# Retention stage: heads taken in fours across both array halves, heads copied by ScalarE, group root on GpSimd

## The chip, the cores and the metric

The kernel runs on one core of one Trainium2 chip. The time is that of the device in microseconds (us), as the median of several executions. The core has TensorE (PE in the rows, its weight loads PEld), VectorE (DVE), ScalarE (ACT), GpSimd (POOL) and SyncE (SP, which issues the transfers). They run side by side and wait for one another through counters (semaphores). TensorE writes to PSUM (8 banks of 512 numbers in each of 128 partitions); VectorE and ScalarE read PSUM, GpSimd does not in this kernel.

## What is computed

Input x is [8, 256, 256] (batch, token, feature). Six residual steps follow each other; only the fifth is changed here, a retention with 16 heads of 16 features:

```python
x = x + 0.5 * _L0_ffn_ref(_layernorm(x), ...)      # ffn 0
x = x + _L0_attn_ref(_layernorm(x), ...)           # project 0, attend, output 0
x = x + 0.5 * _L0_ffn_ref(_layernorm(x), ...)      # ffn 1
x = x + 0.5 * _L1_ffn_ref(_layernorm(x), ...)      # gate 0
x = x + _L1_attn_ref(_layernorm(x), ...)           # project 1, retain, output 1
x = x + 0.5 * _L1_ffn_ref(_layernorm(x), ...)      # gate 1

def _L1_attn_ref(x, w_qkv, w_g, w_proj, gn_weight, gn_bias):
    q, k, v = jnp.split(x @ w_qkv, 3, axis=-1)
    q = _xpos(q, offset=0); k = _xpos(k, offset=0)
    ...
    scores = jnp.einsum('bhtd,bhsd->bhts', q, k) * D ** (-0.5)
    scores = scores * mask[None]                   # causal, with a decay by head
    y = jnp.einsum('bhts,bhsd->bhtd', scores, v)
    ...
    yn = (yg - mu) / jnp.sqrt(var + EPS)           # over the 16 features of a head
    yn = yn.reshape(B * T, C) * gn_weight[None] + gn_bias[None]
    out = jax.nn.silu(x @ w_g) * yn
    return out @ w_proj
```

## The kernel before, in words

The stages of `SCHEDULE` run one after the other, each in a loop over the 8 batches. Every engine has its own program, written by hand in a fixed order; nothing reorders it, and the waits on semaphores (`wait_ge`) are all that ties the engines together. `step(b, p)` is what an engine does in round b, p being the buffer of the two.

In the retention (`retain` of each engine) a batch has 256 tokens in two tiles of 128, and its 16 heads are taken in four quarters q of four heads. Queries and keys of all heads lie in `stack`: of 8 pairs, partitions 0 to 63 hold 8 heads and partitions 64 to 127 the other 8. The decay is already in them, so that only the causal mask is left.

- TensorE, for each quarter: `scores_T` (L715) makes the transposed scores. Of the four blocks of keys by tokens one lies wholly above the diagonal and is left out, so 3 x 4 = 12 matmuls of 64x128 by 128 columns go to three PSUM banks. All four heads of a quarter lie in the same half of the partitions. `weigh` (L615, in `values`) multiplies them with the values, 8 matmuls, into bank 6. `turn_heads` (L591) transposes the result of a whole batch in two halves j, into bank 7.
- VectorE: `mask` (L1390) multiplies the two diagonal blocks by the mask on their way out of PSUM, two for each quarter. `keep_heads` (L1396) copies the transposed heads to `yc`. `variance` (L1401, L1403) sums the squares, and `refine` (L1411 to L1425) makes the reciprocal root with a correction step, in pieces between the masks of the round after.
- ScalarE: `past` (L976) copies the block that needs no mask. `keep_heads` (L926) empties bank 6 into `oT`, one copy for each quarter; the next `weigh` waits for it. `square` (L981) and `root_of_variance` (L985) are the rest of the group norm, its mean having been taken out of the weights beforehand.
- GpSimd: `augment` (L1651) copies the values of the next batch to `vaug`, and `gating` (L1696 to L1702) makes out of `yc`, two batches behind, the four products and sums with root, weight, bias and gate, into `vout`.

Then `output` fetches `vout` (VectorE, `fetch`, L1331), transposes it, multiplies it with `wproj` (L767) and adds it to x; then `gate` begins (L789). Only one buffer pair of `yc` is there, so heads of batch b can be kept when the gating of batch b - 2 is done. Elsewhere in the kernel GpSimd makes the roots of the layer norms by a power of -0.5 (`root`, L1581), for two numbers in each partition.

## Time and profile before

| | us |
|---|---|
| median of 3 runs (lowest, highest) | 642.45 (640.23, 642.52) |
| the profiled execution | 639.21 |
| its span | 637.4 |

| in the span | busy us | share |
|---|---|---|
| TensorE, matmul | 535.6 | 84% |
| VectorE | 490.5 | 77% |
| ScalarE | 336.8 | 53% |
| GpSimd | 219.6 | 34% |

The busy shares are averages over ten stages with different limits. The times of the parts below are those of the profiled execution, counted from the start of its span; its time is 1.8 us longer than the span.

### The profile page before, as it was taken

Reading aid. Unit: us, or ns where it says so; the run is one execution under the profiler, and the core shown is the slowest. Engines: PE = TensorE matmul, PEld = TensorE weight load, DVE = VectorE, ACT = ScalarE, POOL = GpSimd, SP = SyncE. Lnnn points to the kernel's source line nnn. Section 1 sums busy time; section 2 is a strip of 40 time slices with the busy share of each in tenths; the row PEclk is TensorE's granted clock in tenths of the full one; section 3 lists DMA queues with packets and bytes.
Section 4 is the critical chain, followed back from the end, with each engine's and each line's share of the span. In section 5 each row is a group of like instructions: output and inputs, shape, how many; then the busy total and the mean of one; then the engine's idle time right before and its main releaser. Section 6 shows DMA issues by size and latency. Waiting matters only on the chain.

```text
span 637.4 us, 12990 instructions
## 1 busy us (share of the span) xinstructions
PE 535.6 (84%) x4504; PEld 387.6 (61%) x4504; DVE 490.5 (77%) x1117; ACT 336.8 (53%) x556; POOL 219.6 (34%) x218
## 2 busy tenths in 40 slices
PE   1689997995899998995998988869997988788882
PEld 1478786772444444484887855558884655576551
DVE  3988868898888888147789689956654899857995
ACT  4567743341777777725776345434434565523452
POOL 2232513235300000002224177513422366643772
PEclk9799999897899999999999999989995999999997
DMA  8600002466100000004000011104655000010222
GB/s 290 218 2 1 1 21 68 106 158 174 27 1 3 1 2 2 6 0 173 1 0 2 1 34 43 41 17 111 153 135 131 4 1 2 3 40 9 75 91 90
DMA packets 41841, 35.61 MB, mean 56 GB/s; under 512 B 3392, under 2 KB 38592, under 8 KB 41792
## 3 DMA queue, kind: packets, MB, share of 16 engines
q1 hardware_dynamic: 40256, 30.75, 17.0%
q0 software_dynamic: 1536, 4.20, 2.3%
q8 instruction: 32, 0.52, 0.3%
q14 instruction: 17, 0.14, 0.1%
HBM read 16.06 MB, written 2.10 MB: 28 GB/s over the span
## 4 chain that ended last, share of the span: by engine, by line
PE 52%; DVE 26%; issue 12%; ACT 3%; DMA 2%; POOL 2%; DVEq 1%; SPq 1%; ACTq 0%; POOLq 0%
PE ps L615 7%; PE ps L487 7%; PE ps L541 7%; PE ps L473 7%; PE ps L550 5%; PE ps L767 4%; PE ps L518 4%; DVE found L1484 3%; PE ps L443 2%; DVE top L1476 2%; PE ps L591 2%; DVE mx L1285 2%; PE ps L715 2%; PE ps L645 2%; DVE work L1390 1%
## 5 line engine op out<-in xcount | busy, mean ns | idle before, releaser
L1581 POOL TENSOR_TENSOR rstd<-ve,powers 128x2 f32<-128x2 f32 x48 | 37.9, 790 | 229.2 <-DVE ve L1194 228.2
L1285 DVE TENSOR_REDUCE mx<-ps 128x2 f32<-128x512 f32 x128 | 82.3, 684 | 7.9 <-PE ps L518 6.4
L939 ACT ACTIVATE work<-ps,small 128x1024 f32<-128x1024 f32 x64 | 71.0, 1115 | 21.2 <-PE ps L652 20.4
L615 PE MATMUL ps<-work,vaug 128*32 128x256 f32 (+1 forms) x1024 | 71.3, 376 | 11.8 <-DVE vouts L1363 7.1
L473 PE MATMUL ps<-late 128*128 128x256 f16 x512 | 64.7, 289 | 17.1 <-DVE late L1222 10.7
L473 PEld LDWEIGHTS ps<-late 128*128 128x128 f16 x512 | 51.7, 103 | 28.8 <-issue 19.3
L845 ACT ACTIVATE stacks<-ps,b1s 128x256 f32<-128x256 f32 x128 | 51.6, 468 | 30.1 <-PE ps L473 29.6
L541 PE MATMUL ps<-turned_x,wqk 128*128 128x256 f32 x256 | 63.9, 396 | 0.0
L487 PE MATMUL ps<-late,stacks 128*128 128x256 f16 x512 | 60.7, 273 | 1.6 <-DVE stacks L1231 1.6
L1231 DVE SCALAR_TENSOR_TENSOR stacks<-stacks,small 128x1024 f16<-128x1024 f32 x32 | 48.9, 1529 | 14.6 <-ACT stacks L853 14.5
L443 PE MATMUL ps<-ident,turned_x 128*128 128x128 f32 x192 | 30.3, 281 | 32.7 <-DVE turned_x L1202 17.5
L518 PE MATMUL ps<-stacks 64*128 64x256 f16 x256 | 46.4, 289 | 10.6 <-DVE mx L1285 6.2
L487 PEld LDWEIGHTS ps<-late,stacks 128*128 128x128 f16 x512 | 49.9, 98 | 7.8 <-issue 1.1
L541 PEld LDWEIGHTS ps<-turned_x,wqk 128*128 128x128 f32 x256 | 48.9, 197 | 7.6 <-issue 1.4
L1390 DVE TENSOR_TENSOR work<-ps,mT 128x512 f32<-128x512 f32 x64 | 41.9, 677 | 13.1 <-PE ps L715 12.9
L645 PE MATMUL ps<-stacks 64*128 64x256 f16 x256 | 48.5, 278 | 0.0
L652 PE MATMUL ps<-mT,late 64*128 64x256 bf16 x256 | 48.1, 275 | 0.0
L615 PEld LDWEIGHTS ps<-work,vaug 128*32 128x32 f32 x1024 | 25.0, 112 | 37.7 <-issue 23.8
L443 PEld LDWEIGHTS ps<-ident,turned_x 128*128 128x128 f32 x192 | 22.2, 142 | 42.2 <-issue 14.5
L1633 POOL TENSOR_TENSOR ropes<-turn,ropes 128x1024 f16<-128x1024 f32 x16 | 34.1, 2130 | 35.2 <-ACT ropes L887 35.2
L1044 ACT ACTIVATE work<-ps 128x626 f32<-128x626 f32 x32 | 22.1, 691 | 43.6 <-PE ps L793 42.5
L1732 POOL DMA_INDIRECT work<-in_rows,safe x32 | 33.7, 1052 | 28.8 <-issue 23.9
(138 smaller groups left out, 1125.3 us busy)
## 6 DMA issues: line engine op xcount, KB each, us to landing
stacks<-ropes SPq DMA_DIRECT2D x128, 128.0 KB, 2.8
table<-in_c_tables SPq DMA_DIRECT2D x4, 512.0 KB, 7.5
out_x<-x SPq DMA_DIRECT2D x8, 256.0 KB, 2.2
x<-in_L_attn_x SPq DMA_DIRECT2D x1, 1792.0 KB, 12.5
wqkv<-in_L_attn_w_qkv SPq DMA_DIRECT2D x2, 768.0 KB, 6.8
stacks<-in_w1T SPq DMA_DIRECT2D x1, 1024.0 KB, 4.9
stacks<-in_w2T SPq DMA_DIRECT2D x1, 1024.0 KB, 7.0
vouts<-in_gatewT SPq DMA_DIRECT2D x1, 626.0 KB, 7.4
```

The costliest lines, as they stand in the source:

```text
L443: m = nc.tensor.transpose(tr_bank[:, k, j * P:(j + 1) * P], xn[:, p, j, k * P:(k + 1) * P], ident[:])
L473: m = nc.tensor.matmul(bank(1 + q, 2, T)[:, f2, :], w1q[:, k, ft * P:(ft + 1) * P], xx[:, p, k, :], start=(i == 0), stop=(i == 2 * KT - 1))
L487: m = nc.tensor.matmul(bank(5 + p, TT, D)[:, j, :], hx[:, p, ft, j * P:(j + 1) * P], w2q[:, ft, :], start=(ft == 0 and hx is hh), stop=(ft ...
L518: m = nc.tensor.matmul(bank(base + e, 2, T)[:, i, :], stack[rows, b, pair, 0, j * P:(j + 1) * P], stack[rows, b, pair, 1, :], start=True, ...
L541: m = nc.tensor.matmul(bank(1 + 2 * p + which, KT, T)[:, c, :], wqk[:, k, which, c, :], xT[:, p, k, :], start=(k == 0), stop=(k == KT - 1))
L615: m = nc.tensor.matmul(to[32 * g:32 * g + 32, cols], vaug[:, p, j, h, :], rhs, start=(j == 0), stop=(j == TT - 1), tile_position=(0, 32 * g))
L645: nc.tensor.matmul(bank(2 + 2 * j + e, 2, T)[:, s, :], stack[rows, b, 2 * q + s, 1, j * P:(j + 1) * P], stack[rows, b, 2 * q + s, 0, :], s ...
L845: m = nc.scalar.activation(hf[:, p, ft, :], bank(1 + q, 2, T)[:, f2, :], ACT.Gelu, bias=b1s[:, ft:ft + 1], scale=1.0 / XN_SCALE)
L939: nc.scalar.activation(probs[:, q % 2, j], ps[:, 2 + 2 * j:4 + 2 * j, :].rearrange("p a (b n) -> p (a b) n", b=2), ACT.Exp, scale=sc(S_SCA ...
L1231: V.scalar_tensor_tensor(out=hl[:, p, fs, :], in0=hf[:, p, fs, :], scalar=sc(H_SCALE), in1=hh[:, p, fs, :], op0=ALU.mult, op1=ALU.subtract ...
L1285: V.tensor_reduce(mx[:, p, j, 8 * e + pair:8 * e + pair + 2], bank(base + e, 2, T), AX.X, ALU.max).then_inc(max_done, 1)
L1390: V.tensor_tensor(probs[:, q % 2, j, :, 0:P], bank(3 * (q % 2) + 2 * j, 4, P), causal.unsqueeze(1).to_broadcast([P, 4, P]), ALU.mult).then ...
```

## The change

The heads of a quarter are now two from each half of the partitions (e = 0, 1), as they already were in the attention stage. Their scores come in two blocks of four matmuls: the first of the keys of tile 0 with all 256 tokens (`first_keys`, two banks), the second of the keys of tile 1 with the tokens of tile 1 (`last_keys`, half of each of banks 4 and 5). The second block stands behind a weighing in TensorE's program and waits for the masks of the quarter before. So that the features come out in the same places, the gate weights, the projection and the two vectors of the group norm are loaded in the new order of heads, in more and smaller transfers. ScalarE copies the transposed heads (`heads`), and its copy of the unmasked scores (`past`) waits for the first mask. It no longer makes a root; the square takes the factor 1/16 with it. VectorE is left with masks and sums of squares. GpSimd adds the epsilon and takes the power of -0.5 of 32 numbers in each partition (`group_root`), ahead of the gating.

The diff, cut to its core:

```diff
-        gvar, gve, groot, ginv, gfix = (part(table, 6144 + 128 * i, [TT, H]) for i in range(5))
-        grstd = part(table, 6144 + 128 * 5, [2, TT, H])
+        gvar, grstd = (part(table, 6144 + 256 * i, [2, TT, H]) for i in range(2))
+        epsilon, group_powers = (sb(n, [P, TT, H]) for n in ("epsilon", "group_powers"))
...
+        def first_keys(q):
+            return ps[:, 2 * (q % 2):2 * (q % 2) + 2, :].rearrange("p e (s t) -> p (e s) t", s=2)
+        def last_keys(q):
+            return ps[:, 4:6, 256 * (q % 2):256 * (q % 2) + 256].rearrange("p e (s t) -> p e s t", s=2)
...
+                wproj_d = a[f"L{r}_attn_w_proj"].rearrange("(e k q w) n -> e q w k n", e=2, k=KT, q=2)
+                for e in range(2):
+                    for q in range(2):
+                        sp.dma_start(wproj[64 * q + 32 * e:64 * q + 32 * e + 32], wproj_d[e, q]).then_inc(in_wproj, 16)
...
-            sp.dma_start(wg[:], a["L1_attn_w_g"].rearrange("(k p) n -> p k n", p=P)).then_inc(in_wg, 16)
+            wg_d = a["L1_attn_w_g"].rearrange("(k p) (e q w) -> e k p q w", p=P, e=2, q=QUADS)
+            for e in range(2):
+                for k in range(KT):
+                    sp.dma_start(wg[:, k].rearrange("p (q e w) -> p e q w", q=QUADS, e=2)[:, e], wg_d[e, k]).then_inc(in_wg, 16)
...
-                        h = 8 * (g // 2) + 2 * q + g % 2 if r == 0 else 4 * q + g
+                        h = 8 * (g // 2) + 2 * q + g % 2
...
-                def scores_T(b, p, q):
-                    for i, (kj, tj) in enumerate(((0, 0), (0, 1), (1, 1))):
-                        if i == 0:
-                            wait(pe, masked, b * 8 + (2 * q - 2))
-                            wait(pe, copied, b * 4 + (q - 1))
-                        for g in range(4):
-                            rows, pair = slice(64 * (q // 2), 64 * (q // 2) + 64), 4 * (q % 2) + g
-                            m = nc.tensor.matmul(bank(3 * (q % 2) + i, 4, P)[:, g, :],
-                                                 stack[rows, b, pair, 1, kj * P:(kj + 1) * P],
-                                                 stack[rows, b, pair, 0, tj * P:(tj + 1) * P], start=True, stop=True)
-                        m.then_inc(rs_done, 1)
+                def scores(b, q, second):
+                    if second:
+                        wait(pe, masked, b * 8 + 2 * q)
+                    else:
+                        wait(pe, masked, b * 8 + (2 * q - 2))
+                        wait(pe, copied, b * 4 + (q - 1))
+                    for s in range(2):
+                        for e in range(2):
+                            rows, pair = slice(64 * e, 64 * e + 64), 2 * q + s
+                            if second:
+                                to, keys, tokens = last_keys(q)[:, e, s, :], slice(P, T), slice(P, T)
+                            else:
+                                to, keys, tokens = bank(2 * (q % 2) + e, 2, T)[:, s, :], slice(0, P), slice(0, T)
+                            m = nc.tensor.matmul(to, stack[rows, b, pair, 1, keys], stack[rows, b, pair, 0, tokens], start=True, stop=True)
+                    m.then_inc(rs_done, 1)
...
-                        scores_T(b, p, 0)
-                    if preceding(b):
-                        weigh(b - 1, 1 - p, 3)
-                    if not present(b):
-                        turn_out(0, 0, 1)
-                    if present(b):
-                        scores_T(b, p, 1)
-                    if preceding(b):
-                        turn_heads(b - 1, 1 - p, 1, 0)
-                    if present(b):
-                        weigh(b, p, 0)
-                        scores_T(b, p, 2)
-                    if preceding(b):
-                        turn_heads(b - 1, 1 - p, 1, 1)
-                    if present(b):
-                        weigh(b, p, 1)
-                        scores_T(b, p, 3)
-                        weigh(b, p, 2)
+                    for q in range(QUADS):
+                        if present(b):
+                            scores(b, q, False)
+                        if q >= 2 and present(b):
+                            weigh(b, p, q - 2)
+                        elif q < 2 and preceding(b):
+                            weigh(b - 1, 1 - p, q + 2)
+                        if not present(b) and q == 1:
+                            turn_out(0, 0, 1)
+                        if q >= 2 and preceding(b):
+                            turn_heads(b - 1, 1 - p, 1, q - 2)
+                        if present(b):
+                            scores(b, q, True)
...
             def retain():
                 def past(b, q):
-                    act.wait_ge(rs_done, b * 12 + (3 * q + 2))
+                    act.wait_ge(masked, b * 8 + (2 * q + 1))
                     act.wait_ge(pv_done, b * QUADS + (NB * QUADS + q - 1))
-                    nc.scalar.activation(probs[:, q % 2, 0, :, P:T], bank(3 * (q % 2) + 1, 4, P), ACT.Copy).then_inc(copied, 1)
+                    nc.scalar.activation(probs[:, q % 2, 0, :, P:T], first_keys(q)[:, :, P:T], ACT.Copy).then_inc(copied, 1)
+                def heads(b, p, j):
+                    if j == 0:
+                        wait(act, gated, b - 1)
+                    act.wait_ge(o_turned, b * 2 + (2 * NB + j + 1) + START)
+                    nc.scalar.activation(yc[:, p, j], bank(7, H, 32)[:, :, 0:HD], ACT.Copy).then_inc(heads_kept, 1)
                 def square(b, p, j):
                     act.wait_ge(heads_kept, b * 2 + (j + 1) + START)
-                    nc.scalar.activation(ysq[:, j], yc[:, p, j], ACT.Square).then_inc(squared, 1)
+                    wait(act, variance_step, b * 2 + (j - 1))
+                    nc.scalar.activation(ysq[:, j], yc[:, p, j], ACT.Square, scale=HD ** -0.5).then_inc(squared, 1)
...
                 def step(b, p, h):
+                    if preceding(b):
+                        keep_heads(b - 1, 1 - p, 2, 1)
                     if present(b):
                         past(b, 0)
                     if preceding(b):
...
                     if present(b):
                         past(b, 1)
                         keep_heads(b, p, 0, 1)
-                    if present(b):
                         past(b, 2)
                     if preceding(b):
+                        heads(b - 1, 1 - p, 0)
                         square(b - 1, 1 - p, 0)
                     if present(b):
                         keep_heads(b, p, 1, 1)
                         past(b, 3)
+                    if preceding(b):
+                        heads(b - 1, 1 - p, 1)
                     if not present(b):
                         first_keep_out(1)
                     if preceding(b):
                         square(b - 1, 1 - p, 1)
-                    if present(b):
-                        keep_heads(b, p, 2, 1)
-                    if preceding(b):
-                        root_of_variance(b - 1)
-                nc.scalar.activation(sc(29), ident[:, 0:1], ACT.Sqrt)
...
-                    dve.wait_ge(rs_done, b * 12 + (3 * q + 2 * j + 1))
+                    dve.wait_ge(rs_done, b * 8 + (2 * q + j + 1))
                     if j == 0:
                         dve.wait_ge(pv_done, b * QUADS + (NB * QUADS + q - 1))
-                    V.tensor_tensor(probs[:, q % 2, j, :, 0:P], bank(3 * (q % 2) + 2 * j, 4, P),
-                                    causal.unsqueeze(1).to_broadcast([P, 4, P]), ALU.mult).then_inc(masked, 1)
-                def keep_heads(b, p, j):
-                    dve.wait_ge(o_turned, b * 2 + (2 * NB + j + 1) + START)
-                    V.tensor_copy(yc[:, p, j], bank(7, H, 32)[:, :, 0:HD]).then_inc(heads_kept, 1)
-                def variance(b):
-                    for j in range(TT):
-                        dve.wait_ge(squared, b * 2 + (j + 1))
-                        V.tensor_reduce(gvar[:, j], ysq[:, j], AX.X, ALU.add).then_inc(variance_step, 1)
-                    dve.wait_ge(variance_step, b * 3 + 2)
-                    V.tensor_scalar(gve, gvar, 1.0 / HD, LN_EPS, ALU.mult, ALU.add).then_inc(variance_step, 1)
-                def refine(b, p, part_of):
...
                     else:
-                        wait_apart(dve, gated, b)
-                        dve.wait_ge(root_step, b * 4 + 4)
-                        V.tensor_tensor(grstd[:, p], ginv, gfix, ALU.mult).then_inc(group_rstd_ready, 1)
+                        V.tensor_tensor(probs[:, q % 2, 1, :, 0:P].rearrange("p (e s) t -> p e s t", e=2), last_keys(q),
+                                        causal.unsqueeze(1).unsqueeze(1).to_broadcast([P, 2, 2, P]), ALU.mult).then_inc(masked, 1)
+                def variance(b, p, j):
+                    dve.wait_ge(squared, b * 2 + (j + 1))
+                    if j == 0:
+                        wait(dve, group_rstd_ready, b - 1)
+                    V.tensor_reduce(gvar[:, p, j], ysq[:, j], AX.X, ALU.add).then_inc(variance_step, 1)
...
-                    for i in range(4):
+                    for q in range(QUADS):
                         if present(b):
-                            mask(b, i // 2, i % 2)
-                        if two_back:
-                            refine(b - 2, p, i)
-                    if two_back:
-                        refine(b - 2, p, 4)
+                            mask(b, q, 0)
+                            mask(b, q, 1)
+                        if two_back and q == 0:
+                            variance(b - 2, p, 1)
                     if preceding(b) and present(b - 1):
-                        keep_heads(b - 1, 1 - p, 0)
-                    if present(b):
-                        mask(b, 2, 0)
-                        mask(b, 2, 1)
-                    if preceding(b) and present(b - 1):
-                        keep_heads(b - 1, 1 - p, 1)
-                    if present(b):
-                        mask(b, 3, 0)
-                        mask(b, 3, 1)
-                    if preceding(b) and present(b - 1):
-                        variance(b - 1)
+                        variance(b - 1, 1 - p, 0)
...
+                def group_root(b, p):
+                    pool.wait_ge(variance_step, b * 2 + 2 + START)
+                    wait(pool, gate_step, b * 3)
+                    G.tensor_tensor(grstd[:, p], gvar[:, p], epsilon[:], ALU.add).then_inc(root_step, 1)
+                    pool.wait_ge(root_step, b + 1)
+                    G.tensor_tensor(grstd[:, p], grstd[:, p], group_powers[:], ALU.pow).then_inc(group_rstd_ready, 1)
...
+                        group_root(b - 2, p)
                         gating(b - 2, p)
...
+            G.memset(epsilon[:], LN_EPS).then_inc(setup_pool, 1)
+            G.memset(group_powers[:], -0.5).then_inc(setup_pool, 1)
```

TensorE in the retention, before, one piece of a round: `ps<-stacks` are scores, `ps<-work,vaug` is a weighing, `ps<-ident,turned_x` transposes of finished heads; `copied` counts ScalarE's copies, `masked` VectorE's masks, `o_kept` the copies out of bank 6.

```order
L715 MATMUL ps<-stacks 128x128 [waits copied,masked]
L715 MATMUL ps<-stacks 128x128 x11
L591 MATMUL ps<-ident,turned_x 128x128 [waits heads_kept,o_kept]
L591 MATMUL ps<-ident,turned_x 128x128 x3
L615 MATMUL ps<-work,vaug 32x256 [waits vaug_ready,o_kept,copied,masked]
L615 MATMUL ps<-work,vaug 32x256 x3
L615 MATMUL ps<-work,vaug 32x128 x4
L715 MATMUL ps<-stacks 128x128 [waits copied,masked]
L715 MATMUL ps<-stacks 128x128 x11
L591 MATMUL ps<-ident,turned_x 128x128 [waits heads_kept,o_kept]
L591 MATMUL ps<-ident,turned_x 128x128 x3
```

And in the changed kernel, where scores, weighing and transposes meet:

```order
L731 MATMUL ps<-stacks 128x256 [waits copied,masked]
L731 MATMUL ps<-stacks 128x256 x3
L625 MATMUL ps<-work,vaug 32x256 [waits vaug_ready,o_kept,copied,masked]
L625 MATMUL ps<-work,vaug 32x256 x3
L625 MATMUL ps<-work,vaug 32x128 x4
L601 MATMUL ps<-ident,turned_x 128x128 [waits o_kept]
L601 MATMUL ps<-ident,turned_x 128x128 x3
L731 MATMUL ps<-stacks 128x128 [waits masked]
L731 MATMUL ps<-stacks 128x128 x3
L731 MATMUL ps<-stacks 128x256 [waits copied,masked]
L731 MATMUL ps<-stacks 128x256 x3
```

Twelve score matmuls between two weighings have become two blocks of four, of which the second stands behind the transposes, with a wait for the masks of its own.

VectorE in a round of the retention, before, from a first mask on:

```order
L1390 TENSOR_TENSOR work<-ps,mT 128x4x128 [waits pv_done]
L1416 REGISTER_ALU
L1417 TENSOR_TENSOR table<-table 128x32 [waits root_step]
L1387 REGISTER_ALU
L1390 TENSOR_TENSOR work<-ps,mT 128x4x128 [waits rs_done]
L1419 REGISTER_ALU
L1420 TENSOR_SCALAR table<-table 128x32 [waits root_step]
L1424 REGISTER_ALU [waits gated]
L1425 TENSOR_TENSOR table<-table 128x32 [waits root_step]
L1395 ISA
L1396 COPY table<-ps 128x256 [waits o_turned]
```

In the changed kernel:

```order
L1403 ISA [waits rs_done]
L1405 TENSOR_TENSOR work<-ps,mT 128x4x128 [waits pv_done]
L1401 REGISTER_ALU
L1408 TENSOR_TENSOR work<-ps,mT 128x4x128 [waits rs_done]
L1413 ISA
L1416 TENSOR_REDUCE table<-table 128x16 [waits squared]
L1401 REGISTER_ALU
L1403 REGISTER_ALU [waits rs_done]
L1405 TENSOR_TENSOR work<-ps,mT 128x4x128 [waits pv_done]
L1401 REGISTER_ALU
L1408 TENSOR_TENSOR work<-ps,mT 128x4x128 [waits rs_done]
```

Between the masks stand no more root steps and copies of heads (L1411 to L1425, L1396), one sum of squares (L1416) is left.

GpSimd, before, one batch: the copy of values and the gating.

```order
L1651 COPY vaug<-vouts 128x32x16
L1695 REGISTER_ALU
L1696 TENSOR_TENSOR table<-table 128x512 [waits group_rstd_ready]
L1697 ISA
L1698 TENSOR_TENSOR table<-table,gns 128x512 [waits gate_step]
L1699 REGISTER_ALU
L1700 TENSOR_TENSOR table<-table,gns 128x512 [waits gate_step]
L290 REGISTER_ALU
L1702 ISA [waits gate_step]
L1702 TENSOR_TENSOR vouts<-table,late 128x512
```

In the changed kernel:

```order
L1631 COPY vaug<-vouts 128x32x16
L1686 ISA
L298 REGISTER_ALU [waits variance_step]
L1688 TENSOR_TENSOR table<-table,epsilon 128x32 [waits gate_step]
L1689 REGISTER_ALU
L1690 TENSOR_TENSOR table<-table,group_powers 128x32 [waits root_step]
L1676 TENSOR_TENSOR table<-table 128x512 [waits group_rstd_ready]
L1677 REGISTER_ALU
L1678 TENSOR_TENSOR table<-table,gns 128x512 [waits gate_step]
L1679 REGISTER_ALU
L1680 TENSOR_TENSOR table<-table,gns 128x512 [waits gate_step]
L298 REGISTER_ALU
```

Ahead of the gating stand the addition (L1688) and the power (L1690) of 128x32 numbers, each waiting for the one before; the gating waits for the power.

## Rows read from the trace of the kernel before

**Rows 1.** Windows view, four batches: length; busy of PE, PEld, DVE, ACT, POOL; clock.
```profile
504.21:538.35 34.14, 29.86 (x481) 20.58 (x479) 31.81 (x74) 19.35 (x45) 21.84 (x20) 1.00 0.01 2
```

**Rows 2.** Groups of that stretch: line, engine, operation | busy us, mean ns | idle before.
```profile
L1390 DVE TENSOR_TENSOR work<-ps,mT 128x512 f32<-128x512 f32 x32 | 20.9, 674 | 2.1 <-PE ps L715 2.0
...
L976 ACT ACTIVATE work<-ps 128x512 f32<-128x512 f32 x16 | 9.6, 598 | 1.2 <-PE ps L715 0.6
L926 ACT ACTIVATE turned_x<-ps,small 128x256 f32<-128x256 f32 x17 | 8.0, 473 | 9.1 <-PE ps L615 8.8
...
L1698 POOL TENSOR_TENSOR table<-table,gns 128x512 f32<-128x512 f32 x4 | 5.1, 1279 | 0.3
...
L1403 DVE TENSOR_SCALAR table<-table 128x32 f32<-128x32 f32 x4 | 4.1, 1022 | 0.1
...
L1396 DVE COPY table<-ps 128x256 f32<-128x256 f32 x8 | 3.3, 418 | 0.0
L981 ACT ACTIVATE table<-table 128x256 f32<-128x256 f32 x8 | 3.3, 408 | 0.0
L1401 DVE TENSOR_REDUCE table<-table 128x16 f32<-128x256 f32 x8 | 2.9, 408 | 0.0
L1651 POOL COPY vaug<-vouts 128x512 f32 (+1 forms) x4 | 2.4, 611 | 0.1
L1411 DVE RECIPROCAL table<-table 128x32 f32<-128x32 f32 x4 | 1.3, 335 | 0.0
...
L1420 DVE TENSOR_SCALAR table<-table 128x32 f32<-128x32 f32 x4 | 0.6, 162 | 0.0
```

**Rows 3.** Instructions in time order, same stretch: start us, duration us, engine, line [idle].
```profile
515.60 0.86 PE L615 MATMUL ps<-work,vaug 128*32 128x256 f32 x16
...
516.39 0.84 PE L715 MATMUL ps<-stacks 64*128 64x128 f16 x12
516.52 0.47 ACT L926 ACTIVATE turned_x<-ps,small 128x256 f32<-128x256 f32 x1
...
517.16 0.86 PE L615 MATMUL ps<-work,vaug 128*32 128x256 f32 x16
...
519.48 0.66 PE L591 MATMUL ps<-ident,turned_x 128*128 128x128 f32 x4 [0.69 <-ACT turned_x L926]
...
525.48 1.27 POOL L1702 TENSOR_TENSOR vouts<-table,late 128x512 f32 x1 [0.26 <-POOL table L1700]
...
525.69 1.10 DVE L1403 TENSOR_SCALAR table<-table 128x32 f32<-128x32 f32 x1
```

**Rows 4.** The same windows view over the stage's start, with the granted clock (PEclk).
```profile
478.00:482.00 4.00, 0.68 (x13) 0.51 (x10) 2.77 (x5) 3.51 (x5) 2.46 (x2) 0.63 0.77 197
482.00:496.00 14.00, 13.53 (x132) 8.55 (x132) 5.96 (x9) 4.28 (x8) 1.39 (x3) 0.50 0.38 93
```

**Rows 5.** Instructions in time order on TensorE, attention stage, where array halves alternate.
```profile
200.16 0.28 PE L518 MATMUL ps<-stacks 64*128 64x256 f16 x1
200.17 0.28 PE L645 MATMUL ps<-stacks 64*128 64x256 f16 x1
200.28 0.27 PE L518 MATMUL ps<-stacks 64*128 64x256 f16 x1
```

**Rows 6.** Instructions in time order: the gating's first and last, and what follows.
```profile
504.38 1.06 POOL L1696 TENSOR_TENSOR table<-table 128x512 f32<-128x512 f32 x1 [1.91 <-DVE table L1425]
...
508.42 1.27 POOL L1702 TENSOR_TENSOR vouts<-table,late 128x512 f32 x1 [0.26 <-POOL table L1700]
...
563.70 1.27 POOL L1702 TENSOR_TENSOR vouts<-table,late 128x512 f32<-128x512 f32 x1
...
569.66 0.42 DVE L1331 COPY turned_x<-vouts 128x512 f32<-128x512 f32 x1
...
577.83 1.29 PE L789 MATMUL ps<-late,turned_x 128*128 128x313 f32 x4 [0.83 <-issue]
```

**Rows 7.** All instructions of line L1581, GpSimd's power: duration ns min/median/max, first and last start.
```profile
L1581 POOL TENSOR_TENSOR rstd<-ve,powers x48: 683/700/1791, 8.9 to 614.6; 128x2 f32<-128x2 f32 x48
```

42 lines of the change are left out of this document (14 added, 28 removed).

## The prediction

> **What bounds the kernel now.** The change touches one stage, the retention (477.2 to about 556 us), and two loads ahead of it. I read first the busy time of the engines in four whole batches of that stage [rows 1]: in 34.14 us VectorE is busy 31.81 us and TensorE 29.86, ScalarE only 19.35 and GpSimd 21.84. So a batch takes 34.14 / 4 = 8.53 us, and VectorE fills 93% of it. The groups of the same stretch [rows 2] say with what: 8 masks a batch at 0.674 (5.39 us), two copies of heads at 0.418, two sums at 0.408, a scale-and-add L1403 at 1.022, a reciprocal at 0.335 and four small steps like L1420 at about 0.17. That is 5.39 + 0.84 + 0.82 + 1.02 + 0.34 + 0.68 = 9.1 us of records, which overlap a little. TensorE has 7.5 us [rows 3]: four blocks of 12 score matmuls, 516.39 to 517.16 = 0.77 each, four blocks of weighing, 515.60 to 516.39 = 0.79 each, and two of transposes at about 0.6. The two engines are nearly even, and each waits for the other only briefly. Before that, batches 0 and 1 are slower for another reason: TensorE pauses for the value copy of GpSimd, and after this pause its granted clock is 0.50, the lower level (1.2 GHz), from 482 to 496 us [rows 4]; in this stretch it is busy 13.5 of 14 us and sets the pace.
>
> **Score matmuls (TensorE).** 12 matmuls of 128 columns become 4 of 256 and 4 of 128, the same 1536 columns, but now alternating between array rows 0 to 63 and 64 to 127. Whether halves overlap is to be seen in the attention stage, which already alternates [rows 5]: two matmuls of 256 columns start 0.01 us apart, the next pair 0.12 later. So 256-column pairs cost 0.11: the first block 2 x 0.11 = 0.22, the second 2 x 0.055 = 0.11, together 0.33 in place of 0.77. That takes 4 x 0.44 = 1.8 us off a batch of TensorE: 7.5 becomes 5.7. At worst nothing overlaps and 0.7 stays. The two blocks no longer stand together: the second is put behind a weighing and now waits for the masks of the quarter before. Behind it in TensorE's queue stands the next quarter's first block, and the mask of VectorE waits for both.
>
> **VectorE.** It loses the copies (0.84), L1403 (1.02), the reciprocal (0.34) and four small steps (0.68): 2.9 us a batch. Left are 8 masks and 2 sums, 5.39 + 0.82 = 6.2 us. The masks now read over two banks; the same 512 elements, so I keep 0.674 (a row over two banks in one read isn't in the stretch; 0.80 as the bad end would put 1.0 us back).
>
> **ScalarE.** Four copies of scores at 0.598, four of values at 0.473, two squares at 0.408, and new, two copies of heads of 256 elements out of PSUM, at 0.41 to 0.47 by these rows: 2.39 + 1.89 + 0.82 + 0.88 = 6.0 us. The small root disappears, and its table load with it. This engine was idle 43% of the time [rows 1], but now stands in series: each weighing waits until ScalarE has emptied the one bank of the last. From [rows 3]: weighing 0.86, 0.06 to the copy, copy 0.47, and as much again back, 1.45 us. The scores' copies also wait for a mask first. Two quarters of a batch run at this 1.45, two carry a transpose as well (0.22 + 0.79 + 0.6 + 0.11 = 1.72), which is 6.3 us; with copies of scores and heads in the way of it, somewhat more: **6.9 us a batch**, between 6.3 and 7.6.
>
> **TensorE's side of the sum.** Batches 2 to 7 gain 8.5 - 6.9 = 1.6 each, 9.6 us. Batches 0 and 1 run at the lower clock, where scores cost double: about six quarters gain 2 x 0.44 = 0.9 each but give some back to the pace of the copies, 3.5 us. At the end the root's steps leave VectorE's queue, 1 us. Together **14 us**, 9 to 17.
>
> **GpSimd, the term that decides.** Now a batch costs it a copy of values at 0.611 and four gating steps [rows 2, 6]: 504.38 to 508.42, and 1.27 for the last, 5.31 us. New are an addition of 128x32 and a power of 128x32. For the addition the 512-element rows give 32/512 of 1.28 plus a start, 0.15. For the power there is only one row: **0.700 us for two elements** in each partition [rows 7]. Below, it can't be less than 0.70 for 32. Above, if all of it were by element, 16 x 0.70 = 11.2; with 0.10 of it fixed, 0.10 + 16 x 0.60 = 9.7. I take **1.5**: the row is nearest to the lower end if most of it is the call; an ordinary element costs 1.28/512 = 2.5 ns, and 30 more at ten times that add 0.75. The gating works two batches behind, in a chain of its own: the sum of squares, root, four steps, next batch. It begins at 504.38 now; batches 0 and 1 are over about 4 us earlier, so at about 500. A link is 5.31 + 0.15 + power + two hand-overs of 0.07 = 5.6 + power, and four of the eight have a copy between (0.67). The whole chain ends at 500 + 8 x 5.6 + 4 x 0.67 + 8 x power = **547.5 + 8 x power**. Two wait for it. ScalarE's copy of heads needs the buffer of two batches before, with its squares, the next copy of values and the next copy of scores queued behind, and TensorE's weighing behind those; at a link of 7.1 to 7.8 against batches of 6.9 the slack of more than a batch is used up only at the end, so I leave this out up to a power of 2. The other is the last fetch of VectorE, L1331 at 569.66, from which the gate stage follows at 577.83 [rows 6], 8.2 us on. Now the gating ends 4.7 us before that fetch. With the change the gate stage starts at the later of 577.8 - 14 = 563.8 (TensorE's side) and 555.7 + 8 x power. The two cross at a power of 1.0; at 1.5 the gate stage starts at 567.7, **10 us earlier**. At 2.8 nothing is left of the gain, and beyond it each us of power costs eight.
>
> Part of this moves from VectorE to GpSimd. In [rows 2] L1403 takes 1.02 us and L1420, of the same size, 0.16; the first begins while a gating step of GpSimd runs and ends with it [rows 3]. The Trainium skill (Perfetto Trace Analysis, Optimizing Scalar/DVE Operations) says that VectorE and GpSimd share a port, so that moving work from one to the other may not help. By that rule the 1.02 is a wait for the port; it leaves with the step, and masks and sums, which keep 0.674 and 0.408 beside running gating, would lose nothing. The sum stays as it is.
>
> **At no cost.** The weights of gate and projection and the two vectors now come in 4 + 4 + 4 loads in place of 4, the gate's and the vectors' in smaller pieces. These two are issued in the first feed-forward stage and needed only in the second projection and the retention; the projection's are issued ahead of the second feed-forward stage and needed after the retention. In SP's queue they stand ahead of a wait for a whole stage, which covers them; without it a load more would stand between SP and the first stack fill, which TensorE needs. Two small fills at the start lie under GpSimd's wait for its first statistics.
>
> **Rivals.** *The power is nearly all call* (up to 1.0 us): TensorE's side sets the end, 14 us gain, 628. For it: no other GpSimd row shows a cost by element above 2.5 ns. *The power is a chain of steps for each element* (slower): 0.6 us for two columns is 0.3 each. From 2.8 on this ends above the old time. At half that rate, 0.4 + 32 x 0.15 = 5.2, the gate stage would start at 555.7 + 41.6 = 597.3, 19.5 us later: 662. At the full rate, 9.7, it is 633.3, 55.5 later: 698. For it: two elements at 2.5 ns would be 5 ns, and the row has 700; something in it is large, and nothing shows that it is paid once. *The halves don't overlap, or the second block's wait for the masks takes the place of the work removed*: 0.7 a quarter stays on TensorE, the gain falls to some 3 us, 639. Against it stands [rows 5].
>
> **How the numbers follow.** The profiled execution took 639.2 us, the median is 642.4, so I count from the median: 642.4 - 10 = **632.4**. Chances: forecast (power 1.0 to 2.4) 0.33; nearly all call 0.22; power 2.4 to 3.2, where the sum is within 3.2 us of zero, 0.06, and no overlap 0.03; by element from 3.2 to 6 (up to 26 us slower, 668) 0.19, above 6 0.17. Faster by over 0.5% (3.2 us, about what can be told from no change) 0.55, within 0.09, slower 0.36. The range goes from 625 (3 in 100 below: copies at their best) to 668, which leaves out the 0.17 above: 0.2 in all. The forecast's own range is 626 to 639.
>
> **What would show it.** The row of the power with 32 elements: 0.7 to 2.4 for the forecast. Batches of 6.9 us; score blocks of 0.33; VectorE busy under 90% in the stage, with masks and sums alone; ScalarE near 6 us a batch; gating of the last batch ending about 560, the gate stage starting about 568. Wrong would be: GpSimd busy throughout and ScalarE's copies of heads waiting for it; masks over 0.75; score blocks still of 0.7; a clock that falls again within the stage.

## The result, and the profile after

The kernel after takes **659.75 us** (median of 4 runs, 657.35 to 661.48), the kernel before 641.34 beside it: a ratio of **1.0295** (95% interval 1.0238 to 1.0353), 18 us slower. The forecast was 632.4, on the other side. The time lies inside the range, at the rival in which the power is paid by element; "5.2 us, 662" was its example.

The page of the kernel after: engines, then the chain that ended last, by engine and by line.

```profile
PE 537.3 (82%) x4376; PEld 379.6 (58%) x4376; DVE 473.2 (72%) x1053; ACT 341.2 (52%) x562; POOL 265.2 (40%) x236
...
PE 45%; DVE 21%; POOL 14%; issue 12%; ACT 3%; DMA 2%; DVEq 1%; SPq 1%; POOLq 0%; ACTq 0%
POOL table L1690 7%; PE ps L551 7%; PE ps L497 6%; PE ps L483 6%; PE ps L625 6%; PE ps L560 5%; PE ps L528 4%; DVE found L1464 3%; PE ps L776 3%; PE ps L453 2%; DVE mx L1299 2%; DVE top L1456 2%; POOL table L1680 2%; PE ps L655 2%; POOL table L1678 2%
```

One line, L1690, the power of 128x32, holds 7% of the chain. The groups of the retention and what follows it (477 to 600 us; busy us, mean ns | idle before) give its price, and the rows that answer to [rows 2]:

```profile
L1690 POOL TENSOR_TENSOR table<-table,group_powers 128x32 f32<-128x32 f32 x8 | 43.5, 5439 | 0.6
...
L1405 DVE TENSOR_TENSOR work<-ps,mT 128x512 f32<-128x512 f32 x32 | 22.1, 691 | 13.9 <-PE ps L625 13.7
L1408 DVE TENSOR_TENSOR work<-ps,mT 128x512 f32<-128x512 f32 x32 | 21.9, 685 | 19.0 <-PE ps L731 18.5
...
L601 PE MATMUL ps<-ident,turned_x 128*128 128x128 f32 x64 | 12.6, 330 | 19.9 <-ACT table L992 19.8
L1680 POOL TENSOR_TENSOR table<-table,gns 128x512 f32<-128x512 f32 x8 | 10.2, 1276 | 0.6
...
L992 ACT ACTIVATE table<-ps 128x256 f32<-128x256 f32 x16 | 6.1, 382 | 20.5 <-POOL vouts L1682 19.6 <-PE ps L601 0.8
```

The power costs **5.44 us**, eight times. The gating groups hardly wait, while VectorE (L1408), ScalarE (L992) and TensorE (L601) each wait 19 us and more in a single group. The gating works through the batches one after the other, and each batch is one link of GpSimd's chain. The timeline of GpSimd over one link (start, us, line) shows gaps of under 0.1 us between the instructions:

```profile
521.45 1.26 POOL L1682 TENSOR_TENSOR vouts<-table,late 128x512 f32 x1 [0.24 <-POOL table L1680]
522.66 0.61 POOL L1631 COPY vaug<-vouts 128x512 f32 x1
523.23 0.25 POOL L1688 TENSOR_TENSOR table<-table,epsilon 128x32 f32<-128x32 f32 x1
523.56 5.44 POOL L1690 TENSOR_TENSOR table<-table,group_powers 128x32 f32<-128x32 f32 x1
529.08 1.06 POOL L1676 TENSOR_TENSOR table<-table 128x512 f32<-128x512 f32 x1
530.21 1.29 POOL L1678 TENSOR_TENSOR table<-table,gns 128x512 f32<-128x512 f32 x1
531.58 1.26 POOL L1680 TENSOR_TENSOR table<-table,gns 128x512 f32<-128x512 f32 x1
533.09 1.26 POOL L1682 TENSOR_TENSOR vouts<-table,late 128x512 f32 x1 [0.24 <-POOL table L1680]
534.29 0.61 POOL L1631 COPY vaug<-vouts 128x512 f32 x1
```

A link is 534.29 - 522.66 = 11.63 us. So it goes on from 499.95, the first addition, to the end of the last gating. The end of the chain, in the timeline of all engines:

```profile
579.86 5.44 POOL L1690 TENSOR_TENSOR table<-table,group_powers 128x32 f32<-128x32 f32 x1
...
589.25 1.26 POOL L1682 TENSOR_TENSOR vouts<-table,late 128x512 f32<-128x512 f32 x1
...
590.55 0.43 DVE L1345 COPY turned_x<-vouts 128x512 f32<-128x512 f32 x1 [5.96 <-POOL vouts L1682]
...
598.25 1.29 PE L798 MATMUL ps<-late,turned_x 128*128 128x313 f32 x4 [0.83 <-issue]
```

The last fetch (L1345, which answers to L1331 in [rows 6]) waited 5.96 us for the gating; from it the gate stage follows 7.7 us on, at 598.25 against 577.83. TensorE has time to spare, and the granted clock of these stretches is lower (windows: length; busy of PE, PEld, DVE, ACT, POOL; clock):

```profile
511.00:523.00 12.00, 7.70 (x104) 3.97 (x104) 5.99 (x10) 5.73 (x13) 11.45 (x9) 0.86 0.01 1
523.00:535.00 12.00, 7.72 (x105) 4.23 (x105) 5.91 (x10) 5.97 (x14) 11.45 (x9) 0.79 0.00 0
...
558.00:569.00 11.00, 6.26 (x48) 3.70 (x49) 2.02 (x5) 3.42 (x9) 10.54 (x7) 0.50 0.00 0
```

Against [rows 1] TensorE's busy time fell from 29.86 of 34.14 us (clock 1.00) to 7.7 of 12 (0.86 and 0.79).

### The profile page after: what moved, and what is told of

Its sections match the earlier page's. It is cut to its first block, busy times and chain, and to the rows that moved or that the text cites. A ratio compares the mean times of both kernels' runs of the same rounds, so it can differ in the third digit from the quotient of the medians.

```text
span 657.8 us, 12708 instructions
## 1 busy us (share of the span) xinstructions
PE 537.3 (82%) x4376; PEld 379.6 (58%) x4376; DVE 473.2 (72%) x1053; ACT 341.2 (52%) x562; POOL 265.2 (40%) x236
## 4 chain that ended last, share of the span: by engine, by line
PE 45%; DVE 21%; POOL 14%; issue 12%; ACT 3%; DMA 2%; DVEq 1%; SPq 1%; POOLq 0%; ACTq 0%
POOL table L1690 7%; PE ps L551 7%; PE ps L497 6%; PE ps L483 6%; PE ps L625 6%; PE ps L560 5%; PE ps L528 4%; DVE found L1464 3%; PE ps L776 3%; PE ps L453 2%; DVE mx L1299 2%; DVE top L1456 2%; POOL table L1680 2%; PE ps L655 2%; POOL table L1678 2%
## 5 line engine op out<-in xcount | busy, mean ns | idle before, releaser
L625 PE MATMUL ps<-work,vaug 128*32 128x256 f32 (+1 forms) x1024 | 74.9, 392 | 13.0 <-DVE vouts L1377 7.1
L854 ACT ACTIVATE stacks<-ps,b1s 128x256 f32<-128x256 f32 x128 | 51.8, 469 | 31.2 <-PE ps L483 30.6
L625 PEld LDWEIGHTS ps<-work,vaug 128*32 128x32 f32 x1024 | 26.9, 116 | 44.2 <-issue 33.4
L1631 POOL COPY vaug<-vouts 128x512 f32 (+1 forms) x16 | 9.7, 613 | 89.9 <-PE ps L625 89.9
```

What stands on the lines that cost most here:

```text
L625: m = nc.tensor.matmul(to[32 * g:32 * g + 32, cols], vaug[:, p, j, h, :], rhs, start=(j == 0), stop=(j == TT - 1), tile_position=(0, 32 * g))
L854: m = nc.scalar.activation(hf[:, p, ft, :], bank(1 + q, 2, T)[:, f2, :], ACT.Gelu, bias=b1s[:, ft:ft + 1], scale=1.0 / XN_SCALE)
```

## The experiments

**Theory**: the power is paid by element, and GpSimd's chain of eight links sets the end, while the rest of the change gives the forecast 14 us. **Rivals**: the power is long because of its place; the loss comes from the lower clock or from ScalarE waiting for the gating; the new places of scores and heads give nothing.

The kernel before took 642.0, 636.7 and 638.1 us beside the three sets of runs, so the table gives ratios, and from the traces a batch (the distance of GpSimd's value copies), the start of the gate stage, and the stretch from the first score block to it. The kernels with a product, or with fewer columns of power, leave the group root out in whole or in part.

| kernel | median us | ratio to before | batch us | gate stage at | scores to gate stage |
|---|---|---|---|---|---|
| before [rows 1, 6] | | 1 | 8.53 | 577.8 | 100.7 |
| before, in the trace of the ladder below | | | 8.53 | 577.4 | 96.2 |
| after, power of 32 columns | 659.75 | 1.0295 [1.0238, 1.0353] | 11.63 | 598.3 | 118.3 |
| power of 16 | 639.22 | 0.9939 [0.9899, 0.9979] | 9.13 | 579.5 | 98.3 |
| power of 8 | 632.57 | 0.9904 [0.9871, 0.9938] | 7.87 | 571.7 | 91.0 |
| a product, no power | 625.66 | 0.9768 [0.9720, 0.9816] | 7.00 | 564.3 | 87.7 |
| the same once more | 626.84 | 0.9832 [0.9792, 0.9872] | 6.99 | 565.2 | 85.0 |
| product, heads in one half | 628.90 | 0.9886 [0.9842, 0.9929] | 7.32 | 567.5 | 88.0 |
| the same once more | 629.58 | 0.9869 [0.9829, 0.9909] | 7.32 | 570.0 | 89.2 |
| product, heads on VectorE | 628.82 | 0.9873 [0.9850, 0.9895] | 7.37 | 567.8 | 87.4 |
| before with the power alone | 665.29 | 1.0425 [1.0360, 1.0489] | 11.6 | 605.8 | 124.4 |
| before with a product alone | 630.11 | 0.9893 [0.9842, 0.9944] | 7.36 | 568.5 | 90.8 |
| after, root on VectorE | 638.44 | 0.9956 [0.9937, 0.9975] | 8.30 | 575.4 | 96.4 |
| after, root on three engines | **626.83** | **0.9845 [0.9813, 0.9877]** | 7.1 | 565.7 | 85.6 |

The last two columns differ between executions of one program: 0.4 and 4.5 us for the kernel before, 0.9 and 2.7 us for the product. The first two batches make much of that: in the two traces of before the granted clock from 477 to 502 us is 0.66 and 0.86, and the first two distances between value copies are 10.95 and 9.30 us in one, 8.18 and 7.63 in the other.

**The price by width**, apart from the stage.

```diff
+                for width in (1, 2, 4, 8, 16, 32, 64):
+                    for op in (ALU.pow, ALU.add):
+                        G.tensor_tensor(ladder_out[:, 0:width], ladder_in[:, 0:width], ladder_power[:, 0:width], op).then_inc(setup_pool, 1)
```

> The kernel before, with a ladder appended to GpSimd's program behind the attention stage: power and addition of 128 x 1, 2, 4, 8, 16, 32 and 64 numbers, each waiting for the one before; the results are used by nobody. Theory (the power is paid by element): the two rows known are 0.70 us for 2 columns and 5.44 for 32, a line through them is 0.158 us a column, so 1.0 for 4, 1.65 for 8, 2.9 for 16, 5.4 for 32 and 10.5 for 64; the additions stay at 0.2 to 0.4 us. Rival (what made 5.44 in the changed kernel is its place: another engine at the same memory, or the data): 32 columns alone, with a constant as data, take 0.7 to 2 us.

The view of the ladder's line, short windows around single powers (ns: min/median/max):

```profile
L1688 POOL TENSOR_TENSOR ladder_out<-ladder_in,ladder_power x1: 578/578/578, 247.0 to 247.0; 128x1 f32<-128x1 f32 x1
L1688 POOL TENSOR_TENSOR ladder_out<-ladder_in,ladder_power x1: 708/708/708, 247.9 to 247.9; 128x2 f32<-128x2 f32 x1
L1688 POOL TENSOR_TENSOR ladder_out<-ladder_in,ladder_power x1: 1005/1005/1005, 248.9 to 248.9; 128x4 f32<-128x4 f32 x1
L1688 POOL TENSOR_TENSOR ladder_out<-ladder_in,ladder_power x1: 1637/1637/1637, 250.3 to 250.3; 128x8 f32<-128x8 f32 x1
L1688 POOL TENSOR_TENSOR ladder_out<-ladder_in,ladder_power x1: 2899/2899/2899, 252.3 to 252.3; 128x16 f32<-128x16 f32 x1
L1688 POOL TENSOR_TENSOR ladder_out<-ladder_in,ladder_power x1: 5433/5433/5433, 255.6 to 255.6; 128x32 f32<-128x32 f32 x1
L1688 POOL TENSOR_TENSOR ladder_out<-ladder_in,ladder_power x1: 10667/10667/10667, 261.4 to 261.4; 128x64 f32<-128x64 f32 x1
```

From 16 to 32 columns (5433 - 2899) / 16 = 158 ns a column, and 2899 - 16 x 158 = 0.37 us remain as a call. This line gives 0.53 for one column and 10.5 for 64, against 0.58 and 10.67 in the rows. With a constant as data and in another stage, 32 columns cost the same 5.43: its place and the data are not the cause. An addition of 4 columns took 0.20 us.

**The power at 0, 8 and 16 columns**, in the changed kernel.

```diff
-                    G.tensor_tensor(grstd[:, p], grstd[:, p], group_powers[:], ALU.pow).then_inc(group_rstd_ready, 1)
+                    G.tensor_tensor(grstd[:, p], grstd[:, p], group_powers[:], ALU.mult).then_inc(group_rstd_ready, 1)
```

(`grstd[:, p, 0, 0:8]` and `grstd[:, p, 0]` with the power left in, for 8 and 16 columns.)

> The changed kernel with the power replaced by a product of the same shape, so that the group root is left out and everything else stays. Theory (GpSimd's chain of eight links is what bounds the stage, and the halves, the masks and the heads on ScalarE give what was forecast): the product costs 0.25 us in place of 5.44, the chain ends 8 x 5.2 = 41.5 us earlier, at 549, long before TensorE's side; the gate stage starts near 564 and the time is 641.3 - 14 = 627, between 624 and 632. Rival 1 (the new places of scores and heads cost as much as they give, so that the loss is not the power's alone): 638 or more. Rival 2 (the clock of 0.8 in the stage is a cost of its own): batches stay above 8 us and the clock in the stage stays near 0.8.

> The changed kernel with a product in place of the power (the group root left out) once more, beside the next two on one chip: again 0.977 of the kernel before, batches of 7.0 us, 87.7 us from the first score block to the gate stage.

> The changed kernel with the power on only 16 of the 32 columns, so that half of the roots are left out. Theory (price by element, times eight links): the power takes 2.9 us, the chain ends 8 x 2.53 = 20 us earlier, near 570, the gate stage starts near 578 as in the kernel before, and the time is 659.8 - 20 = 639.5, from 637 to 643. Rival (the price is for the call, or the loss comes from the lower clock and from ScalarE's copies of heads that wait): the power stays at 5, or the time stays at 650 or more.

> The changed kernel with the power on 8 of the 32 columns, so that three quarters of the roots are left out. Its price alone is 1.64 us, near the 1.5 that the prediction took. Theory (the prediction failed by that price only): GpSimd's chain ends near 547.5 + 0.8 + 8 x 1.64 = 561.4, the gate stage starts near 569.6, and the time is 631 to 633, 0.984 to 0.989 of before. Rival (the price is not the only failed term, since ScalarE waits for the gating at this price too): 636 or more.

Without the power the loss is gone, and a gain of the forecast's 14 us is there (16.3 and 11.3 us between the medians of the two sets). The batch is 7.0, the clock 1.00, and GpSimd's last gating is over before the last fetch (timeline of all engines, product in place of power):

```profile
549.07 1.27 POOL L1682 TENSOR_TENSOR vouts<-table,late 128x512 f32<-128x512 f32 x1
...
556.08 0.42 DVE L1345 COPY turned_x<-vouts 128x512 f32<-128x512 f32 x1
...
564.26 1.03 PE L798 MATMUL ps<-late,turned_x 128*128 128x313 f32 x3 [0.83 <-issue]
```

The forecast had 563.8 for TensorE's side. From 16 to 32 columns the price rises by 2.53 us and the stretch by 20.0: 7.9 us for each us of price, the eight links. A lower clock or ScalarE's waits, if they had a cost of their own here, would come on top of it, and there is no room for that.

From 8 to 16 columns it is another path. The price rises by 1.26 us (1.65 to 2.91) and the stretch by 7.3: six links, not eight. In the timeline of all engines at 8 columns, ScalarE's copy of the last batch's heads waits 3.00 us for the sixth gating, TensorE's transposes wait for the copy, and the whole output stage follows; the last fetch waits for nothing of GpSimd, which is done 2.1 us before it:

```profile
545.44 1.26 POOL L1682 TENSOR_TENSOR vouts<-table,late 128x512 f32<-128x512 f32 x1
...
546.74 0.38 ACT L992 ACTIVATE table<-ps 128x256 f32<-128x256 f32 x1 [3.00 <-POOL vouts L1682]
...
547.27 0.70 PE L601 MATMUL ps<-ident,turned_x 128*128 128x128 f32 x4 [2.81 <-ACT table L992]
...
560.13 1.28 POOL L1682 TENSOR_TENSOR vouts<-table,late 128x512 f32<-128x512 f32 x1
...
563.51 0.42 DVE L1345 COPY turned_x<-vouts 128x512 f32<-128x512 f32 x1
```

The gate stage starts 25.0 us after this sixth gating (546.70 to 571.69), and at 16 columns 24.9 after it (554.65 to 579.54). So three paths end the stage: TensorE's side, six links and 25 us, and eight links and 8 us. The last two meet where two links and 8 us make 25, near the 2.9 of 16 columns. My expectation for 8 columns had only the first and the third: it put the gate stage at 569.6 and the ratio at 0.984 to 0.989, and 571.7 and 0.9904 came out (the time, put at 631 to 633, was met).

**Each part alone, and each part undone.** The power alone is the kernel before with root steps and `Sqrt` removed and the addition and power on GpSimd added (L1688 and L1690 in the kernel after); the product alone is that with `ALU.mult`. Halves and heads were undone in the changed kernel with a product:

```diff
-                            rows, pair = slice(64 * e, 64 * e + 64), 2 * q + s
+                            rows, pair = slice(64 * (q // 2), 64 * (q // 2) + 64), 4 * (q % 2) + 2 * e + s
```
```diff
-                    nc.scalar.activation(yc[:, p, j], bank(7, H, 32)[:, :, 0:HD], ACT.Copy).then_inc(heads_kept, 1)
+                    V.tensor_copy(yc[:, p, j], bank(7, H, 32)[:, :, 0:HD]).then_inc(heads_kept, 1)
```

> The kernel before with one part of the change alone: the group root by GpSimd's addition and power. Scores, heads and their order stay as they were. Theory (GpSimd's chain alone sets the end): a link is 5.31 + 0.25 + 5.44 and the hand-overs, 11.0 us, with a copy in four of the eight; from a start near 501 the chain ends at 501 + 88 + 3 = 592, the gate stage starts near 600 against 577.8, and the time is 641 + 22 = 663, from 659 to 667. Rival (the loss needs the new places of heads and scores as well, by which ScalarE waits for the gating): 641 to 655.

> The kernel before with its root steps gone from VectorE and ScalarE and a product of 128x32 on GpSimd in their place (the group root is left out); scores and heads as before. Theory (TensorE needs the halves for the rest of the gain): VectorE falls from 9.1 to 7.1 us a batch, but TensorE keeps its 7.5, so that batches take 7.7 to 8.0 us in place of 8.5; with the tail's 1 us that is 4 to 6 us: 635 to 638 against 641 before. Rival (the relief of VectorE is the whole gain): batches of 7.0 to 7.3, within 2 us of the changed kernel without its power.

> The changed kernel with the power replaced by a product (the group root left out), and the four heads of a quarter taken from the same half of the array again, in the same number of matmuls with the same columns; the heads land in another place than they should. Theory (the two halves overlap, so that a block costs half): a quarter's scores take 0.65 to 0.7 us in place of 0.33, TensorE has some 1.4 us a batch more; of this about 1 us a batch reaches the end, and the time is 625.7 + 8 = 634, from 630 to 638. Rival (the gain of the 14 us comes from VectorE's relief alone, and the halves are off the path): 625 to 628.

> As the run before it (product in place of the power, root left out), with the four heads of a quarter in one half of the array (they land in another place). The earlier run showed batches of 7.3 us, 0.3 more. Theory (the halves are worth 0.3 us a batch here, since TensorE waits for ScalarE and VectorE anyway): 2 to 3 us slower than the run before it. Rival (the halves are worth the 7 us that the ratios of two different chips seem to show): 5 us or more.

> The changed kernel with the power replaced by a product (the group root left out), and the two copies of heads given back to VectorE, after the masks of the third and fourth quarter. Theory: VectorE gets 0.84 us a batch more (6.2 to 7.0), ScalarE 0.76 less; VectorE's masks stand on the path between TensorE's blocks, so some 0.3 to 0.8 us a batch reach the end: 628 to 632. Rival (ScalarE, in series with each weighing, is what holds the batch at 7 us): 621 to 625, faster than with heads on ScalarE.

The power alone makes 665.29, so the loss needs neither the halves nor the heads on ScalarE. Its chain ended at 597.4 and not at 592: the first link began only at 506.7, behind a stretch (480 to 505 us) at a clock of 0.66; from there its eight links took 90.7 us, as in the kernel after (590.5 - 499.95 = 90.6).

My expectation for the product alone missed. It gives 8.0 us of the 11.3 that the changed kernel with a product has on the same chip (638.1, 630.1, 626.8): **VectorE's relief is most of the gain**, and the rest of the change adds 3.3. TensorE then is the bound, busy throughout (windows view; the kernel before with the product, then the changed kernel with it):

```profile
505.00:540.00 35.00, 35.00 (x573) 24.48 (x571) 30.21 (x58) 23.16 (x48) 28.76 (x35) 1.00 0.01 2
```
```profile
505.00:540.00 35.00, 30.63 (x508) 17.59 (x508) 29.76 (x51) 27.33 (x61) 29.90 (x35) 1.00 0.01 2
```

For the halves I had first expected 8 us; that comparison was across two chips and left it open. Side by side, where I expected 2 to 3, it is 629.58 - 626.84 = 2.7 us, 0.3 a batch. The score groups of such a stretch say why (32 matmuls a batch; with the product, heads in one half, then in both):

```profile
L731 PE MATMUL ps<-stacks 64*128 64x128 f16 (+1 forms) x152 | 13.7, 244 | 0.0
```
```profile
L731 PE MATMUL ps<-stacks 64*128 64x128 f16 (+1 forms) x148 | 9.4, 245 | 0.0
```

13.7 / 152 x 32 = 2.9 us a batch against 2.0: TensorE saves 0.9, but no engine is full any more (30.6 of 35, 29.8, 27.3, 29.9), and what reaches the end is 0.3. The heads are alike: on VectorE the batch is 7.37, 0.38 more, for 0.84 us of copies.

**Two other homes for the root.** The first keeps it off GpSimd: VectorE adds epsilon, ScalarE takes the root, VectorE the reciprocal and four correction steps in one piece after the second quarter's masks.

```diff
+                        if two_back and q == 1:
+                            refine(b - 2, p)
-                        group_root(b - 2, p)
```

> The changed kernel with the group root given back to ScalarE (square root) and VectorE (epsilon, reciprocal, three steps of correction and a product, of 128x32 each); scores across both halves and heads copied by ScalarE stay. Theory: GpSimd's link is again 5.3 us and bounds nothing; VectorE has 6.2 us a batch plus a reciprocal of 0.34, four small steps of 0.17 and one that waits for GpSimd (1.02) = 8.2 us with its gaps in part filled, against 9.1 before; so a batch takes 7.3 to 8.0 us in place of 8.5, and the time is 630 to 637. Rival (VectorE's queue now waits for ScalarE's root, which stands behind the copies of scores): batches of 8.5 and more, 641 or above.

It beats before by 0.4%, at 638.44 between its theory (630 to 637) and its rival (641), and its batch of 8.30 is near the rival's 8.5. Timeline of one batch, VectorE's piece and ScalarE's copy:

```profile
516.28 0.35 DVE L1430 RECIPROCAL table<-table 128x32 f32<-128x32 f32 x1 [0.26 <-ACT table L1003]
...
516.67 0.19 DVE L1432 TENSOR_TENSOR table<-table 128x32 f32<-128x32 f32 x1
...
517.34 0.19 DVE L1439 TENSOR_TENSOR table<-table 128x32 f32<-128x32 f32 x1
517.52 0.69 DVE L1411 TENSOR_TENSOR work<-ps,mT 128x512 f32<-128x512 f32 x1
...
518.33 0.60 ACT L986 ACTIVATE work<-ps 128x512 f32<-128x512 f32 x1 [1.66 <-DVE work L1411]
```

From 516.28 to 517.52 no mask is made, and ScalarE's score copy waits 1.66 us for the next one, TensorE's weighing behind it. The records of the piece add up to 1.1 us; the batch is 8.30 in place of 7.0. In the kernel before the same steps stood one by one between masks; whether that would be cheaper in the changed order no run tests.

The second leaves VectorE an addition with halving (0.18) and the reciprocal, ScalarE the root, and gives the four correction steps to GpSimd as plain products and a subtraction. Both leave nothing out.

```diff
+                    G.tensor_tensor(gfix, ginv[:, p], ginv[:, p], ALU.mult).then_inc(root_step, 1)
+                    G.tensor_tensor(gfix, gfix, gvar[:, p], ALU.mult).then_inc(root_step, 1)
+                    G.tensor_tensor(gfix, halves_of_three[:], gfix, ALU.subtract).then_inc(root_step, 1)
+                    G.tensor_tensor(grstd[:, p], ginv[:, p], gfix, ALU.mult).then_inc(group_rstd_ready, 1)
```

> The changed kernel with the group root in three pieces, a complete computation: VectorE adds epsilon and halves (0.18 us) and takes a reciprocal (0.35), ScalarE takes the square root (0.22), GpSimd makes the correction in four steps of 128x32 numbers (4 x 0.25 and three hand-overs of 0.07 = 1.2 us) ahead of the gating. Theory (a link of GpSimd is then 5.3 + 1.2 + 0.3 = 6.8 us, beside batches of 7.0): the chain ends near 558, the gate stage starts at 564 to 567, and the time is 626 to 630. Rival (the root's way through three engines keeps masks or ScalarE's copies waiting, as in the kernel with the whole root on VectorE, whose batches take 8.37 us): 636 or more.

GpSimd's timeline in it:

```profile
514.61 0.61 POOL L1648 COPY vaug<-vouts 128x512 f32 x1
...
515.17 0.24 POOL L1704 TENSOR_TENSOR table<-table 128x32 f32<-128x32 f32 x1
...
515.50 0.26 POOL L1706 TENSOR_TENSOR table<-table 128x32 f32<-128x32 f32 x1
...
515.83 0.25 POOL L1708 TENSOR_TENSOR table<-halves_of_three,table 128x32 f32<-128x32 f32 x1
...
516.16 0.25 POOL L1711 TENSOR_TENSOR table<-table 128x32 f32<-128x32 f32 x1
```

Four steps from 515.17 to 516.41 are 1.24 us in place of 0.25 + 5.44. **626.83 us, 0.9845 [0.9813, 0.9877] of before**: it is faster than both kernels, and lies where the kernels without any root lie.

## Why the prediction was wrong, point by point

- **The power (the step that failed).** "I take 1.5": it is 5.44. I took the row of 0.700 us to be mostly a call and let 30 more columns cost 0.75 us; they cost 30 x 158 ns = 4.7. By the ladder, of the 0.70 some 0.37 is the call and 0.33 the two columns, and it is this smaller part that grows 16 times. With 5.44 in it the formula 555.7 + 8 x power gives 599.2; 598.25 was measured. So the path of eight links was right, and the term of the power was mis-sized by 3.9 us, eight times over.
- **Link and chain.** 5.6 us without power plus a copy in four of eight: 11.37 with 5.44 in it, measured 90.6 / 8 = 11.3. The addition, taken as 0.15, is 0.25. The chain starts at 499.95 (about 500 forecast), though the stage began 2.8 us later than before.
- **TensorE's side.** 14 us (9 to 17) forecast. Without the power the gate stage starts 12.2 to 13.6 us earlier (577.8 and 577.4 against 564.3 and 565.2). The stretch to it is shorter by 13.0 and 15.7 against the first trace of before, by 8.5 and 11.2 against the second. The batch is 7.0 (6.9 forecast, 6.3 to 7.6). The 6.9 was built on ScalarE in series with each weighing; moving the heads off ScalarE made the batch longer, not shorter, and which wait makes the 7.0 is not shown, so the match is in part luck.
- **Where these 14 us come from** was put wrong. I gave the halves 1.8 us a batch on TensorE, with 0.33 for a quarter's scores; 2.0 / 4 = 0.5 came out. TensorE saves about 1.3 a batch on scores (16.4 us for 233 matmuls before, so 3.4 for 48, against 2.0), but the end sees 0.3 of the halves' share. VectorE's 2.0 us of root steps, which I counted but did not rank, bring most of it.
- **ScalarE's heads behind the gating (a second step that failed)**, left out "up to a power of 2": at 1.65 this wait already sets the end, through the sixth gating, which ends 25 us before the gate stage. There the formula gives 555.7 + 8 x 1.65 = 568.9, and 571.7 was measured, 0.7 of the difference from a later start of the chain. The median of 632.57 beside a forecast of 632.4 for a power of 1.5 is luck: the kernel before took 638.1 there and not 642.4, so the gain is 5.6 us in place of 10, and the forecast's ratio of 0.984 lies outside 0.9871 to 0.9938. At 5.44 these waits are longer (19.6 us, and TensorE waits 19.8 behind them), but there the eight links end later and set the end.
- **Break-even** at 2.8: at 2.91 the kernel is still 0.6% faster than before; 0.0061 x 642 = 3.9 us, at 8 a us 0.5 more, so it would lie at about 3.4. By the start of the gate stage (579.5 against 577.8 and 577.4), at six links a us, it is about 2.6. The 2.8 lies between.
- **Masks over two banks** 0.69 (0.674 kept, 0.80 as the bad end), heads on ScalarE 0.38 (0.41 to 0.47). The loads are not seen in the start of the retention: 476.6 to 480.2 us with the change (the kernel after and the two products), 477.2 and 481.2 before.
- The chances gave 0.36 to "slower by element" with only one row of two elements between 0.7 and 9.7. The rival's sentence, "two elements at 2.5 ns would be 5 ns, and the row has 700; something in it is large, and nothing shows that it is paid once", was the better reading. L1420 does 32 elements in 0.16 us in all [rows 2], which spoke against a call of 0.70 too, though only as a hint, since it is on VectorE. What steps a power is made of, no run shows.

## What to carry to other kernels

An operation known only from a narrow row has two unknowns, a call and a price by element; before moving a wide one onto an engine, measure it at two widths, above all when it stands in a chain of eight links. Where a buffer ties an engine to another that is two batches behind, follow that wait to the end of the stage too; at a power of 1.65 it, and not the chain's own end, decided. GpSimd, at 64% of a batch [rows 1], had room for 1.2 us of plain steps, not for 5.4. Small steps that must stay on the engine that paces the others cost what they delay; handing them to an engine with slack gave 626.83 us in place of 638.44.

## What the runs showed of the hardware

- GpSimd's power costs about 0.37 us and 158 ns a column, with a constant or the stage's variances in it (0.58 us for one column, 10.67 for 64); a product or subtraction of 128x32 takes 0.25. The Trainium skill (GPSIMD Engine Reference, Performance pitfalls for Q7 kernels) says that a chain of dependent fp32 steps is paid for each element; the ladder agrees that the price is one by element, at 158 ns a column.
- Some small VectorE steps beside a running GpSimd one end with it. In the kernel with the root on VectorE:

```profile
551.43 1.27 POOL L1704 TENSOR_TENSOR table<-table,gns 128x512 f32<-128x512 f32 x1
551.68 1.06 DVE L1426 TENSOR_SCALAR table<-table 128x32 f32<-128x32 f32 x1
...
554.18 1.26 POOL L1708 TENSOR_TENSOR vouts<-table,late 128x512 f32<-128x512 f32 x1
...
554.35 1.13 DVE L1436 TENSOR_SCALAR table<-table 128x32 f32<-128x32 f32 x1
```

  551.68 + 1.06 = 552.74 against 552.70, and 555.48 against 555.44; with GpSimd idle L1426 takes 0.18. A product of two tiles, L1432, takes 0.67 us beside a GpSimd step and 0.19 alone. The reciprocal L1430 keeps its 0.35 and the sum L1422 its 0.42 beside the same steps. The Trainium skill (SBUF — State Buffer, SBUF: two separate sides) says that the two engines share a port pair, and that a GpSimd instruction, or a VectorE one that has two SBUF inputs or runs in a 2-port mode, holds it to its end; the rows of L1426, L1432 and L1436 agree, and no row shows the mode of an instruction. A mask, which reads PSUM, keeps 0.69 beside such steps, and so the relief of VectorE was not lost to a busier GpSimd.
